# Two VectorE moves in the middle turns, an own TensorE order in turns 0 to 3, and the last transposes copied by ScalarE

**Profile.** The page is one execution under the profiler, slowest core; times in us unless marked ns, Lnnn a source line. Parts: engine busy times, 40 slices in busy tenths (PEclk is TensorE's granted clock), DMA queues, the critical chain, the costliest instruction groups (busy, mean ns, idle before and its releaser), DMA issues.

```text
span 505.9 us, 11362 instructions; the slowest of 8 cores (497.6 to 505.9 us)
## 1 busy us (share of the span) xinstructions
PE 464.8 (92%) x3832; PEld 218.4 (43%) x3832; DVE 390.4 (77%) x621; ACT 315.1 (62%) x396; POOL 169.2 (33%) x118
## 2 busy tenths in 40 slices
PE   0599998999999999999999999999999999899994
PEld 0454444444444444444444444444444444444542
DVE  0084568688887888788888888788887888999986
ACT  0125866566666677666676776666766766877633
POOL 8100223333233233332332333322332333333360
PEclk9999999999999999999999999999999999999998
DMA  6999954536654565556555665555544445476333
GB/s 64 164 171 169 257 130 106 105 85 145 146 121 107 130 145 117 123 138 147 121 128 109 144 125 119 139 142 123 120 106 116 124 126 86 115 167 177 86 84 125
DMA packets 82808, 65.15 MB, mean 129 GB/s; under 512 B 67776, under 2 KB 68288, under 8 KB 82752
## 3 DMA queue, kind: packets, MB, share of 16 engines
q1 hardware_dynamic: 75984, 51.17, 38.4%
q0 software_dynamic: 6768, 13.26, 20.2%
HBM read 44.63 MB, written 16.78 MB: 121 GB/s over the span
## 4 chain that ended last, share of the span: by engine, by line
PE 63%; DVE 18%; issue 10%; ACT 4%; DMA 3%; DVEq 1%; POOL 1%; ACTq 0%; POOLq 0%
PE pW L500 18%; PE pW L421 13%; PE pW L486 13%; PE pS L431 6%; DVE st L783 5%; PE pW L452 5%; DVE xr L778 4%; DVE attn L768 4%; DMA XT<-xt 3%; PE pW L411 3%; ACT EX L636 3%; PE pW L406 2%; DVE xb L778 2%; DVE Rrec L763 1%; DVE x L860 1%
## 5 line engine op out<-in xcount | busy, mean ns | idle before, releaser
L636 ACT ACTIVATE EX<-pS,shift 128x2048 bf16<-128x2048 f32 x96 | 188.6, 1965 | 63.5 <-PE pS L431 63.5
L369 POOL TENSOR_TENSOR xb<-x,beta_b 128x1024 f32<-128x1024 bf16 x32 | 68.3, 2135 | 205.6 <-DVE x L860 196.2
L421 PE MATMUL pW<-XT,wq_sb 128*128 128x512 bf16 x512 | 121.2, 382 | 0.0
L500 PE MATMUL pW<-wo_sb,attnT 128*128 128x512 bf16 x496 | 116.6, 379 | 1.2
L377 POOL TENSOR_TENSOR xr<-xr,bo_b 128x1024 f32<-128x1024 f32 x32 | 75.5, 2361 | 90.1 <-DVE EX L755 90.1
L623 ACT ACTIVATE QT<-pW,bq_sb 128x512 bf16<-128x512 f32 x64 | 44.0, 687 | 69.3 <-PE pW L421 67.4
L755 DVE TENSOR_TENSOR EX<-EX,mask_s 128x2048 bf16<-128x2048 bf16 x64 | 80.7, 1260 | 6.7 <-ACT EX L636 6.7
L830 DVE TENSOR_TENSOR xb<-pW,xb 128x1024 f32<-128x1024 f32 x48 | 58.6, 1222 | 21.4 <-PE pW L486 18.5
L500 PEld LDWEIGHTS pW<-wo_sb,attnT 128*128 128x128 bf16 x496 | 44.7, 97 | 63.3 <-issue 16.5
L421 PEld LDWEIGHTS pW<-XT,wq_sb 128*128 128x128 bf16 x512 | 46.4, 98 | 49.4 <-issue 3.4
L452 PEld LDWEIGHTS pW<-VB,EX 128*128 128x128 bf16 x1512 | 50.3, 97 | 34.2 <-issue 32.6
(11 more groups left out here) (77 smaller groups left out, 366.4 us busy)
## 6 DMA issues: line engine op xcount, KB each, us to landing
xr<-x SPq DMA_DIRECT2D x32, 512.0 KB, 4.0
y<-xb SPq DMA_DIRECT2D x31, 512.0 KB, 4.8
XT<-xt POOLq DMA_DIRECT2D x32, 256.0 KB, 5.3
wq_sb<-wq POOLq DMA_DIRECT2D x8, 256.0 KB, 22.1
wo_sb<-wo POOLq DMA_DIRECT2D x4, 512.0 KB, 37.0
bo_b<-bo SPq DMA_DIRECT2D x1, 512.0 KB, 8.4
beta_b<-beta SPq DMA_DIRECT2D x1, 512.0 KB, 5.5
y<-xb SPq DMA_DIRECT2D x2, 256.0 KB, 2.2
```

The costliest lines, as they stand in the source:

```text
L369: gp.tensor_tensor(xb[:, r1 % 4 * D:(r1 % 4 + 1) * D], x1[:, r1 % 2 * D:(r1 % 2 + 1) * D], beta_b, ALU.add).then_inc(gp_b, 1)
L421: i = pe.matmul(p, wq_sb[:, t * 1024 + c * 128:t * 1024 + (c + 1) * 128], rhs_x(g, c), start=c == 0, stop=c == 7)
L500: i = pe.matmul(ps, attnT[:, p % 2 * D + c * 128:p % 2 * D + (c + 1) * 128], wo_sb[:, half * 4096 + c * 512:half * 4096 + (c + 1) * 512], ...
L636: act.activation(EX[:, e0:e0 + 2048], pS, AF.Exp, bias=shift).then_inc(act_e, 1)
```

**Starting point.**

| | before |
|---|---|
| time, median of 3 runs | 504.89 us (504.47 to 505.76) |
| the profiled execution: its time, its span on the slowest core | 507.39 us, 505.9 us |
| spans of the 8 cores | 497.6 to 505.9 us |
| granted TensorE clock, mean of each core | 0.992 to 0.999 |
| TensorE matmul busy | 464.8 us (92%) |
| VectorE busy | 390.4 us (77%) |
| ScalarE busy | 315.1 us (62%) |
| GpSimd busy | 169.2 us (33%) |
| TensorE's waits: first x tiles (DMA) | 17.8 us, 2 times |
| TensorE's waits: `av` for VectorE's `attn` | 7.6 us, 25 times |
| TensorE's waits: scores for ScalarE's EX | 5.0 us, 7 times |

**Reference program.**

```python
q = x @ Wq + bq                  # 16 heads of 64; k, v: 2 heads
# each position sees the 256 positions around it (128 before, 127 after)
probs = softmax(q @ k_window)
attn  = probs @ v_window
x1    = layernorm(x + attn @ Wo + bo)
# ffn: Wr, Wi are 512 x 512, unfolded from small tensor-train factors
re, im = split(x1)
out = concat(re @ Wr.T - im @ Wi.T + br,  re @ Wi.T + im @ Wr.T + bi)
y   = layernorm(x1 + out)
```

**Modification.**

- VectorE, turns 4 to 27: `x_sum` moves from the head of the turn to just before the statistics of the previous ffn tile, and the mask of the second block moves behind both ffn additions.
- Turns 0 to 3: the order of TensorE's work is written out for each turn, with the bank list to match; VectorE's order in these turns is adapted (two of four gate copies later in turn 0, one addition before `v_out` in turns 2 and 3).
- End: the two copies of TensorE's transposes from PSUM go from VectorE to ScalarE.

```diff
@@ wlist
-            G = [(("G", n), (n,)) for n in range(4)] if i == 0 else []
-            wlist += S[:1] + G + A[:1] + Q[:1] + A[1:] + S[1:2] + Q[1:2] + V + O[:1] + S[2:] + K + Q[2:] + O[1:]
+            if i == 0:
+                G = [(("G", n), ((n + 2) % 4,)) for n in range(4)]
+                wlist += S[:1] + G[:2] + Q[:1] + S[1:2] + Q[1:] + V + S[2:] + K + G[2:]
+            elif i == 1:
+                wlist += S[:1] + A[:1] + Q[:1] + S[1:2] + A[1:] + Q[1:2] + S[2:] + Q[2:] + V
+            elif i == 2:
+                wlist += S[:1] + A[:1] + Q[:1] + S[1:2] + A[1:] + Q[1:] + S[2:] + V + O
+            else:
+                wlist += S[:1] + A[:1] + Q + S[1:2] + A[1:] + O[:1] + S[2:] + V + O[1:]
...
-    empties = {..., "T": dve_w, "H": dve_w}
+    empties = {..., "T": act_w, "H": dve_w}
@@ tensor
                 scores(s, 0)
-                if s == 0:
-                    for n in range(4):
-                        gates(n)
                 if p >= 0:
                     av(p, 0)
+                if s == 0:
+                    gates(0)
+                    gates(1)
...
                     q_proj(q[0])
-                    if p >= 0:
+                    if s == 0:
+                        scores(0, 1)
+                        q_proj(q[1])
+                        v_tile(take_w(("V", t)), 0, t).then_inc(pe_w, 1)
+                        scores(0, 2)
+                        k_proj(1)
+                        gates(2)
+                        gates(3)
+                    elif r < 0:
+                        scores(s, 1)
                         av(p, 1)
-                    if r < 0:
-                        scores(s, 1)
-                        for n in q[1:2]:
-                            q_proj(n)
-                        v_tile(take_w(("V", t)), 0, t).then_inc(pe_w, 1)
-                        if o >= 0:
+                        if s < 3:
+                            q_proj(q[1])
+                        else:
                             wo(o, 0)
                         scores(s, 2)
-                        if j == 0:
-                            k_proj(g + 1)
-                        for n in q[2:]:
-                            q_proj(n)
-                        if o >= 0:
+                        if s == 1:
+                            q_proj(q[2])
+                        v_tile(take_w(("V", t)), 0, t).then_inc(pe_w, 1)
+                        if s == 2:
+                            wo(o, 0)
+                        if s >= 2:
                             wo(o, 1)
                     else:
+                        av(p, 1)
                         q_proj(q[1])
@@ scalar, after the turns (a copy_t of its own)
+            def copy_t(n, dst, slot):
+                u = ("T", n)
+                act.wait_ge(pe_w, wpos[u] + 1)
+                act.activation(dst[:, slot:slot + D], bank(u).bitcast(BF16), AF.Copy).then_inc(act_w, 1)
...
             x1_norm(N3)
+            copy_t(0, attnT, N1 % 2 * D)
...
             rstd(N1, dve_v1, mv1, ln1, rs1, act_r1, n_ln + 4)
+            copy_t(1, x1T, N1 % 2 * XW)
@@ vector
-                if 0 <= r < K3:
-                    x_sum(r)
...
                 if s == 0:
-                    for n in range(4):
-                        gate_out(n)
+                    gate_out(0)
+                    gate_out(1)
...
                         masked(s, 1)
+                        if s == 3:
+                            o_residual(o, 0)
                         v_out((g + 1) * 4 + j, 1)
                         if s == 0:
+                            gate_out(2)
+                            gate_out(3)
...
+                        if o == 0:
+                            o_residual(o, 0)
                         if o >= 0:
-                            o_residual(o, 0)
                             o_stats(o, 0)
                     else:
+                        x_sum(r)
                         if r >= 1:
                             f_stats(r - 1, 0)
                             f_stats(r - 1, 1)
                         f_residual3(r, False)
+                        f_residual3(r, True)
                         masked(s, 1)
-                        f_residual3(r, True)
                         o_residual(o, 0)
...
-            copy_t(0, attnT, N1 % 2 * D)
...
-            copy_t(1, x1T, N1 % 2 * XW)
```

More of the change, by code:

```diff
@@ L203, in build_nc @@
               (("F", 2 * N2), (1,)), (("F", 2 * N2 + 1), (7,)), (("F", 2 * N1), (2,)), (("F", 2 * N1 + 1), (3,))]
-    empties = {"G": dve_w, "Q": act_w, "K": act_w, "V": dve_w, "F": dve_w, "O": dve_w, "A": dve_n, "S": act_e, "T": dve_w, "H": dve_w}
+    empties = {"G": dve_w, "Q": act_w, "K": act_w, "V": dve_w, "F": dve_w, "O": dve_w, "A": dve_n, "S": act_e, "T": act_w, "H": dve_w}
     wpos, wbank, wempty, wfree = {}, {}, {}, {}
@@ L868, in out_norm @@
                                 ALU.subtract, ALU.mult).then_inc(dve_o, 1)
[L870 to L873, removed]
             for s in range(NT):
```

**Estimate beforehand.** TensorE was taken to bound turns 4 to 27, VectorE the tail. Gains of 12.0, 1.3 and 0.7 us made 504.9 - 14.0 = 490.9 us; allowing for new waits, 492.5 us was predicted, range 489 to 498.

**After the run.** Change in run time: -2.6%.

The changed kernel takes 492.47 us (median of 4 runs, 491.3 to 493.14) against 505.32 us before (4 runs, 504.47 to 505.94): a ratio of 0.9744 with a 95% interval of 0.9717 to 0.9771, so 12.85 us or 2.5% faster. The profiled execution took 491.3 us, with a span of 489.8 us on its slowest core.

What follows compares the result with a forecast made beforehand.

Steps and rivals of the forecast that it cites:

- First wait: Second attn*V pair, turns 4 to 27: x_sum ahead of the norm costs 0.41 us; moving it wins 0.32 in 24 turns.
- the rest foreseen: Second attn*V pair, turns 4 to 27: a wait of about 0.09 us stays once x_sum is moved away.
- Second wait: wo's second half after the V tile: 0.68 us becomes 0.44 with the mask moved, 0.24 won in 18 turns.
- The sum of the middle: Turns 4 to 27: 24 x 0.32 + 18 x 0.24 = 12.0 us won.
- new waits: Whole kernel: some of the gain will meet a new wait, so 492.5 us is likelier than 490.9.
- First turns: Turns 0 to 3: new orders fill TensorE's waits for EX (about 0.45 us) and a bank (0.72); net about 1.3 us.
- The price: Turn 1: the gates' late copies and the two differences delay the first norm by some 0.5 us.
- The tail: End, VectorE the path: each copy takes some 0.5 us, TensorE's last products stand close behind; 0.7 us counted.
- The way to slower: Later mask delays GpSimd's xr addition into VectorE's next bf16 work, in each of 24 turns; about 510 us; slower 0.03.

**Why the prediction was right.**

**The main cause.** The kernel became 12.85 us faster (492.47 us, ratio 0.9744) because TensorE, which sets the pace of turns 4 to 27, lost two waits in each plain turn and one in each turn with a K projection: that stretch went from 345.33 to 332.83 us, 12.5 us, on all eight cores alike. A plain turn went from 13.97 to 13.41 us, one with a K projection from 15.48 to 15.14.

**First wait: x_sum ahead of the first norm.** TensorE's second attn*V pair waits until VectorE's norm has emptied the first pair's banks, and VectorE ran x_sum, the sum of the halves of x1T, just before that norm. The prediction took a wait shown as 0.25 us and said that 0.41 were lost there and 0.32 to be won, by comparing the distance between two starts (2.14 us) with the 1.73 us that the same eight matmuls need elsewhere. Right: with x_sum alone put back, plain turns took 13.75 us, 0.34 more, and the kernel 500.55 us. With x_sum at the turn's head but behind the norm they stayed at 13.41 us, so it is not x_sum's 0.4 us that cost, but its standing ahead of the one result that TensorE waits for. Even the rest foreseen (0.09 us) is there: the pair starts 1.80 us after the projection, 0.07 above the 1.73.

**Second wait: the bank of the shared product.** The second half of the output projection goes into the bank of the shared ffn product, which VectorE's second ffn addition empties, and the mask of the second block stood ahead of that addition. The prediction said 0.24 us in each of the 18 turns without a K projection. With the mask alone put back between the two additions, plain turns took 13.64 us, 0.23 more, K-projection turns did not change, turns 4 to 27 took 3.8 us more and the kernel 495.71 us. Of the 18, 17 showed it; turn 6 took 13.63 us with the mask moved and 13.64 with it back.

**The sum of the middle.** 12.0 us were forecast (24 x 0.32 + 18 x 0.24), 12.49 measured. The two terms alone come to 11.9: 0.337 us in each of 24 turns and 0.226 in 17 of them, so the first was a little short and the second a little long. The rest was not in the forecast. Turn 4 won a further 0.24 us from the new first turns (15.38 us with the old ones, 15.14 with the new). Turn 11 won a further 0.35 us: in turns 11 and 22 before, VectorE stood idle for 0.53 us instead of 0.17 ahead of the first norm. After, the pause of turn 11 comes behind the norm (0.24 us, ahead of the mask), where TensorE does not wait for it, and only turn 22, with 13.77 us, still has it ahead. What the pause is, no run shows; that it moved is luck. Nothing new took the place of the waits, because VectorE, 390 of 506 us busy, had 0.80 us and 0.55 us idle in a turn, and these shrank to 0.46 and none. The prediction took 1.6 us off its sum for new waits; in the middle there were none to be seen.

**First turns.** 1.3 us were forecast net, 1.72 measured (40.99 to 39.27 us). The price was mis-sized: the prediction said that the late gate copies and the differences delay the first norm of turn 1 by some 0.5 us; it came 1.8 us later in its turn, the second attn*V pair idles 0.89 us behind it, and turn 1 got longer, 9.55 to 9.99 us. What was won is larger too, some 2.6 us where the net forecast implies 1.8: the waits for the exponentials at the turns' starts, 0.45 us each, went at the heads of turns 1 to 4 alike, and with the bank wait turn 3 fell from 10.24 to 9.02 us. With the first turns put back alone, turns 0 to 3 took 40.8 us on five cores and up to 41.8 on the others, and turns 4 to 27 only 0.2 us more, so the gain is not given back in turn 4.

**The tail.** The prediction gave each of the two copies some 0.5 us of VectorE's path and counted 0.7 in all, since TensorE's last products stand close behind; 0.42 us were measured (77.05 to 76.63 us from turn 28 to the end). With both copies back on VectorE that stretch took 77.1 instead of 76.6 us. The first copy brings all of it: TensorE's last transposes, which come ahead of the second copy, already start 0.4 us earlier (62.67 instead of 63.08 us after the first scores of turn 28). The second copy brings nothing more: on ScalarE it takes 1.02 us instead of 0.69 and ends only 0.1 us earlier, and the additions behind it now wait 0.52 and 0.24 us for TensorE's products. No run moved one copy alone; this is read from the traces.

**The total.** The stretches sum to 14.6 us, near the forecast's full sum of 14.0, while the medians differ by 12.85. The difference most likely lies in what whole runs add: the arrival of the first x tiles ahead of turn 0, with first scores between 34 and 43 us over the cores and kernels, and a clock dip in turn 28 that costs about 1 us, on 2 of 8 cores before and 4 of 8 after. The slowest core is the one with bad luck there. Medians move by a microsecond with it: the kernel before had 505.32 and 506.34 us in two rounds of runs. The 1.6 us that the prediction took off were meant for new waits that did not come, so that its likeliest time of 492.5 us met the measured 492.47 so closely is chance; its mechanism and its sum are not.

**The way to slower.** The prediction feared that the later mask pushes GpSimd's `xr` addition into VectorE's bf16 work of the next turn. In a plain turn after the change that addition runs from 244.43 to 246.79 us, and the next bf16 operation between SBUF tiles starts at 248.62: 1.8 us apart. The collision itself is real, though. With x_sum back at the turn's head it showed in turn 4: 1.21 us instead of 0.40, and a turn of 16.28 us. In the changed kernel it meets masks outside turns 4 to 27, which take 1.22 us alone (core 7, turns 2 and 28):

```profile
56.97 2.35 POOL L384 TENSOR_TENSOR xr<-xr,bo_b 128x1024 f32<-128x1024 f32 x1 [20.76 <-DMA xr<-x]
57.74 2.65 DVE L777 TENSOR_TENSOR EX<-EX,mask_s 128x2048 bf16<-128x2048 bf16 x1 [0.22 <-ACT EX L651]
...
414.23 2.14 POOL L376 TENSOR_TENSOR xb<-x,beta_b 128x1024 f32<-128x1024 bf16 x1 [5.66 <-DVE x L882]
415.87 1.58 DVE L777 TENSOR_TENSOR EX<-EX,mask_s 128x2048 bf16<-128x2048 bf16 x1
```

The Trainium skill says on its page "SBUF — State Buffer", section "SBUF: two separate sides", that VectorE (in a two-port mode or with two SBUF inputs) and GpSimd take one pair of ports as an exclusive lock for a whole instruction, and the other one blocks; the trace agrees: one mask started 1.58 us and the other 0.50 us ahead of the end of GpSimd's addition, and both ended 1.08 us after it, about their own length, as if nothing had been done before; x_sum, of 0.40 us, ended 0.29 us after it.

**What to carry to other kernels.**

Where one engine sets the pace, look for the instruction that it waits for, and see what its producer runs just ahead of it: work that nobody waits for yet belongs behind it, and one place further back can be enough. Measure such waits as the distance between two starts against the same pair elsewhere in the trace; here 0.25 us of shown idle time were 0.41 us, and a wait of 0.24 us was not in the list of waits at all. Judge small parts by stretches between fixed marks on every core, which agreed within 0.15 us in both kernels here, rather than by the whole time, which the first loads move by several microseconds.

**What the hardware showed that was not expected.**

In turn 28, scores wait 1.83 us for the exponentials, in both kernels. On some cores, 2 of 8 before and 4 of 8 after, the granted clock is lower in the microseconds behind it. The windows view of the changed kernel, core 1 and then core 7 (window, us, then busy time and matmuls of TensorE, the other engines, granted clock, DMA):

```profile
413.00:420.00 7.00, 5.17 (x28) 1.96 (x25) 6.19 (x10) 5.66 (x8) 4.48 (x2) 0.76 0.44 115
```

```profile
413.50:420.50 7.00, 5.17 (x43) 2.16 (x39) 6.52 (x11) 5.65 (x8) 4.49 (x2) 1.00 0.45 112
```

Sixteen matmuls of `wo` took 5.31 us on core 1 and 3.63 on core 7, right behind the same wait:

```profile
415.19 0.61 PE L438 MATMUL pS<-QT,KT 64*128 64x512 bf16 x4 [1.83 <-ACT EX L651]
415.73 5.31 PE L507 MATMUL pW<-wo_sb,attnT 128*128 128x512 bf16 x16
```

```profile
415.63 0.61 PE L438 MATMUL pS<-QT,KT 64*128 64x512 bf16 x4 [1.82 <-ACT EX L651]
416.18 3.63 PE L507 MATMUL pW<-wo_sb,attnT 128*128 128x512 bf16 x16
```

On these cores the stretch from turn 28 to the end takes 77.5 to 77.8 us instead of 76.6 (after) and 78.0 to 78.1 instead of 77.1 (before), about 1 us. The granted clock has two levels, 2.4 and 1.2 GHz; 0.76 is a mean over a window that holds some of each. The Trainium skill, "TensorE: Matmul & The Clock Gate", "Part 1: The HAM clock gate", says that the throttled state is the default and that activity releases it; the fall behind a wait agrees, but why the same wait costs one core the clock and another not, no run here shows.
